# Attention scores from two fp32 parts per operand in half of TensorE's rows, with even and odd query tiles on opposite halves

### What does this kernel compute?

```python
x = x + 0.5 * ffn(layernorm(x))          # FFT, (128,128) complex weights, inverse FFT, bias
latent = layernorm(x) @ Wc_down
q = (latent @ Wq_up).reshape(B, T, 16, 8)
k, v = split(latent @ Wkv_up)            # 8 columns each
att = einsum('bthd,bsd->bhts', q, k) / sqrt(8)
att = softmax(where(causal, att, -inf))
x = x + einsum('bhts,bsd->bthd', att, v).reshape(B, T, 128) @ Wc_proj
x = x + 0.5 * ffn(layernorm(x))
```

### Which lines change?

Queries and keys are split in two parts that are rounded to the fp32r type instead of three in bf16. The four products of parts take 32 rows of the contraction; a 33rd row of zeros against ones is added in sweep 1, and in sweep 2 two more rows hold the two parts of the maximum. Queries and keys are stored twice: query tiles with an even index use partitions 0 to 63, those with an odd index partitions 64 to 127. Sweep 1 alternates between the two kinds of tile; sweep 2 takes one query tile of all four heads (4 x 128 columns) against one key tile at a time instead of one head with up to 512 queries. The causal mask is added by two matmuls of 64 rows per tile, for all heads of it at once. The planner keeps a time for each half of the rows, and a charge where the engine turns from halves to whole.

```diff
@@ -15,10 +15,17 @@
 GH = 4
 GROUPS = HEADS // GH
 UNITS = B * GROUPS
-PARTS = 3
+PARTS = 2
 ROWS = PARTS * PARTS * HD
-ROWS_MAX = ROWS + PARTS
-ROWS_ALL = 96
+ROWS_S1 = ROWS + 1
+ROWS_S2 = ROWS_S1 + PARTS
+SIDES = 2
+HALF = P // SIDES
+QW = BLK // SIDES
+QT = TILES // SIDES
+MAXIMA = PARTS * GH * TILES // SIDES
+PLACED = (0, 2, 1, 3)
+Q_STORED = 16 * SIDES * PARTS
 NT = T // P
 PROBS = 4
 SLOTS = 4
...
+def alternating(tiles):
+
+    sides = [[t for t in tiles if t[0] % SIDES == g] for g in range(SIDES)]
+    sides.sort(key=len)
+    out = []
+    for pair in itertools.zip_longest(sides[1], sides[0]):
+        out += [t for t in pair if t is not None]
+    return out
+
+
+FIRST_HALF = alternating([t for t in sweep1_tiles() if t[0] < NT // 2])
+S1 = FIRST_HALF + alternating([t for t in sweep1_tiles() if t[0] >= NT // 2])
 N1 = len(S1)
-N1_HALF = sum(t[0] < NT // 2 for t in S1)
...
-        out += [(s, h, per) for h in range(0, GH, per)]
-    return out
+    return [(s, t) for s, (_, u, c, ki, w, first) in enumerate(GROUP) for t in range(first // P, TILES)]
 
 
...
+    def on_pe(self, took):
+
+        self.pe = max(self.pe, *self.side_free) + TURN + took
+        self.side_free = [self.pe + TURN] * SIDES
+
+    def on_side(self, g, took, last):
+
+        self.side_free[g] = max(self.pe, self.side_free[g]) + took
+        self.pe = max(self.pe, self.side_free[g] - last)
+        return self.side_free[g]
+
     def on_dve(self, ready, took):
         self.dve = max(self.dve, ready) + took
...
     def run_pv(self):
         s = self.n_pv
-        self.pe += .25
+        self.on_pe(.05)
         for i in (s, s + 1):
             self.items.append(("pv", i))
             self.pe += GROUP[i][4] / 600 + .01
             self.pv_end[i] = self.pe
+        self.side_free = [self.pe + TURN] * SIDES
         self.n_pv += 2
         n, u, c, ki, w, first = GROUP[s + 1]
...
             def load_half(u, c):
 
-                src = q_dram[u // GROUPS, c, u % GROUPS]
-                sp.dma_start(q_sb[0:ROWS, u % SLOTS, c, :, :].rearrange("p h t -> p (h t)"),
-                             src.rearrange("a (d h) t -> (a d) (h t)", h=GH).unsqueeze(0)
-                             .broadcast_to([PARTS, PARTS * HD, GH * BLK])).then_inc(q_loaded[u % SLOTS][c], 16)
+                for g in range(SIDES):
+                    src = q_dram[u // GROUPS, c, u % GROUPS, g]
+                    dst = q_sb[HALF * g:HALF * g + ROWS, u % SLOTS, c, :, :].rearrange("p h t -> p (h t)")
+                    sp.dma_start(dst.bitcast(f32),
+                                 src.rearrange("a (d h) t -> (a d) (h t)", h=GH).unsqueeze(0)
+                                 .broadcast_to([PARTS, PARTS * HD, GH * QW])
+                                 ).then_inc(q_loaded[u % SLOTS][c], 16)
...
             def sweep1(n, u, t):
 
                 tb, lo, width, h0, heads, diagonal = S1[t]
-                b, slot = u // GROUPS, u % SLOTS
-                queries, at = q_sb[0:ROWS, slot, tb // TILES, :, :], P * (tb % TILES)
+                b, slot, g = u // GROUPS, u % SLOTS, HALF * (tb % SIDES)
+                queries, at = q_sb[g:g + ROWS_S1, slot, tb // TILES, :, :], P * (tb % TILES // SIDES)
                 if t == 0:
                     if u == 0:
-                        pe.wait_ge(q_direct, 16 * PARTS * PARTS)
...
-                ps = s1p[n % 3]
+                ps = s1p[n % 3][:, 0:heads * width].rearrange("p (e w) -> p e w", e=heads)
                 for e in range(heads):
-                    last = mm(ps[:, e * width:(e + 1) * width], queries[:, h0 + e, at:at + P],
-                              k_sb[0:ROWS, b, lo:lo + width], start=True, stop=not diagonal)
-                    if diagonal:
-                        last = mm(ps[:, (e + 1) * width - P:(e + 1) * width], causal16[:, :],
-                                  ident16[:, :], start=False, stop=True)
+                    last = mm(ps[:, e, :], queries[:, h0 + e, at:at + P], k_sb[g:g + ROWS_S1, b, lo:lo + width],
+                              start=(e == 0), stop=not diagonal)
+                if diagonal:
+                    for half in range(SIDES):
+                        key = width - P + HALF * half
+                        last = mm(ps[:, :, key:key + HALF], mask16[g:g + HALF, SIDES + half, :],
+                                  mask16[g:g + HALF, 0, 0:HALF].unsqueeze(1).broadcast_to([HALF, heads, HALF]),
+                                  start=False, stop=(half == 1))
                 last.then_inc(s1_ready, 1)
 
...
             def scores(n):
-                s, h0, per = ST[n]
+                s, t = ST[n]
                 _, u, c, ki, w, first = GROUP[s]
-                b, slot = u // GROUPS, u % SLOTS
-                if ki == 0 and h0 == 0:
+                b, slot, g = u // GROUPS, u % SLOTS, HALF * (t % SIDES)
+                at = P * (t // SIDES)
+                if ki == 0 and t == 0:
                     pe.wait_ge(max_loaded[slot], max_count(u, c))
                 exp_until(n - 2)
-                ps = st[n % 3]
-                for e in range(per):
-                    last = mm(ps[:, e * w:(e + 1) * w], k_sb[0:ROWS_MAX, b, P * ki:P * ki + P],
-                              q_sb[0:ROWS_MAX, slot, c, h0 + e, first:BLK],
-                              start=True, stop=ki < 4 * c)
-                    if ki >= 4 * c:
-                        last = mm(ps[:, e * w:e * w + P], ident16[:, :], causal16[:, :],
-                                  start=False, stop=True)
+                diagonal = TILES * c + t == ki
+                ps = st[n % 3][:, :].rearrange("p (h t) -> p h t", h=GH)
+                last = mm(ps, k_sb[g:g + ROWS_S2, b, P * ki:P * ki + P], q_sb[g:g + ROWS_S2, slot, c, :, at:at + P],
+                          start=True, stop=not diagonal)
+                if diagonal:
+                    for half in range(SIDES):
+                        seen_by = HALF * (half + 1)
+                        last = mm(ps[:, :, 0:seen_by], mask16[g:g + HALF, half, :],
+                                  mask16[g:g + HALF, SIDES + half, 0:seen_by].unsqueeze(1)
+                                  .broadcast_to([HALF, GH, seen_by]), start=False, stop=(half == 1))
                 last.then_inc(st_ready, 1)
 
             def warm(n):
 
                 exp_until(n - 2)
+                g = HALF * (ST[min(n, len(ST) - 1)][1] % SIDES)
                 for e in range(WARM_FILL):
-                    mm(st[n % 3][:, e * P:(e + 1) * P], ident16[:, :], ident16[:, :], start=True, stop=True)
+                    mm(st[n % 3][:, e * P:(e + 1) * P], mask16[g:g + HALF, 0, :], mask16[g:g + HALF, 0, :],
+                       start=True, stop=True)
 
             def values(s):
...
+                    at = P * t - GROUP[s][5]
+                    if at == 0 and s >= PROBS:
                         act.wait_ge(pv_done, s - PROBS + 1)
                     act.wait_ge(st_ready, n + 1)
                     nc.scalar.activation(
-                        probs[:, s % PROBS, h0:h0 + per, 0:w],
-                        st[n % 3][:, 0:per * w].rearrange("p (e w) -> p e w", e=per),
+                        probs[:, s % PROBS, :, at:at + P], st[n % 3][:, :].rearrange("p (h t) -> p h t", h=GH),
                         ACT.Exp, scale=SCALE).then_inc(exp_done, 1)
                 elif item[0] == "take":
                     last = max(s for s, g in enumerate(GROUP) if g[0] == item[1])
...
                     dot(misc_free[at])
                 elif name == "q":
-
                     dve.wait_ge(q1_ready, seen(q1_ready))
-                    linked(v.tensor_tensor(q_rest[m][:, :], bank_[:, :], q_parts[m][:, 0, :], ALU.subtract))
-                    second = v.tensor_copy(q_parts[m][:, 1, :], q_rest[m][:, :])
-                    if key == 0:
-                        linked(second)
-                        dot(q2_first)
-                        v.tensor_tensor(q_parts[m][:, 2, :], q_rest[m][:, :], q_parts[m][:, 1, :],
-                                        ALU.subtract).then_inc(q_ready, 1)
-                    else:
-                        second.then_inc(q2_ready, 1)
+                    v.tensor_tensor(q_parts[m][:, 1, :, :].rearrange("p g t -> p (g t)"), bank_[:, :],
+                                    q_parts[m][:, 0, :, :].rearrange("p g t -> p (g t)"), ALU.subtract
+                                    ).then_inc(q_ready, 1)
```

More of the change, by code:

```diff
@@ L44, in constants @@
     c[:, C_NSIN:C_NSIN + P] = -np.sin(turn)
-    c[:, C_CAUSAL:C_CAUSAL + P] = np.where(j[:, None] > j[None, :], HIDE, 0.0)
+    causal = np.where(j[:, None] > j[None, :], HIDE, 0.0)
+    for half in range(SIDES):
+        for n, rows in enumerate((np.eye(P), causal)):
+            at = C_MASK + P * (SIDES * n + half)
+            c[:, at:at + P] = np.tile(rows[HALF * half:HALF * (half + 1)], (SIDES, 1))
     return c.astype(np.float32)
@@ L210, in run_job @@
         self.items.append(("job", name, key))
[L211 removed]
```

(106 more changed lines are left out.)

152 lines of the change are left out of this document (69 added, 83 removed).

### What did one profiled run look like?

The page is one execution under the profiler, slowest core; times in us unless marked ns, Lnnn a source line. Parts: engine busy times, 40 slices in busy tenths (PEclk is TensorE's granted clock), DMA queues, the critical chain, the costliest instruction groups (busy, mean ns, idle before and its releaser), DMA issues.

```text
span 606.1 us, 13190 instructions
## 1 busy us (share of the span) xinstructions
PE 578.7 (95%) x5101; PEld 325.6 (54%) x5101; DVE 477.9 (79%) x1186; ACT 383.4 (63%) x834; POOL 106.7 (18%) x383
## 2 busy tenths in 40 slices
PE   7867999999999999999999999999999999999998
PEld 6754664645454555555464645555555545553347
DVE  3747698988899899997989899988788979874113
ACT  2323227685677487785778685867585776767851
POOL 4203031020021242210212314100003030101200
PEclk7769599999999999999999999999999999998999
DMA  6011101000100110011000110111000100000000
GB/s 182 4 60 55 80 18 46 3 21 21 68 23 21 30 40 21 19 49 40 22 21 21 48 38 4 38 49 40 6 38 3 38 3 18 3 2 2 18 1 19
DMA packets 16977, 18.67 MB, mean 31 GB/s; under 512 B 2427, under 2 KB 14555, under 8 KB 16915
## 3 DMA queue, kind: packets, MB, share of 16 engines
q1 hardware_dynamic: 16243, 17.47, 8.7%
q10 hardware_dynamic: 672, 0.36, 0.2%
HBM read 11.90 MB, written 5.24 MB: 28 GB/s over the span
## 4 chain that ended last, share of the span: by engine, by line
PE 84%; ACT 7%; DVE 5%; issue 2%; DMA 1%; POOL 0%; ACTq 0%; SPq 0%; DVEq 0%
PE o_ps L774 22%; PE s1p L724 21%; PE st L748 20%; PE st L752 5%; PE s1p L727 5%; PE misc L655 4%; ACT probs L868 4%; PE st L760 2%; PE misc L650 2%; ACT z L850 2%; DVE mx_pair L1037 1%; PE misc L685 1%; DMA wkv<-in_w_kv 1%; DVE mx L1037 1%; ACTq L826 0%
## 5 line engine op out<-in xcount | busy, mean ns | idle before, releaser
L868 ACT ACTIVATE probs<-st 128x512 f32<-128x512 f32 (+2 forms) x640 | 311.5, 565 | 146.7 <-PE st L752 99.8
L1037 DVE TENSOR_REDUCE mx_pair<-s1p 128x1 f32<-128x512 f32 (+3 forms) x432 | 261.1, 660 | 40.8 <-PE s1p L724 25.2
L724 PE MATMUL s1p<-k_sb,q_sb 72*128 72x512 bf16 (+3 forms) x768 | 226.0, 334 | 4.2 <-issue 3.1
L748 PE MATMUL st<-q_sb,k_sb 75*128 75x512 bf16 (+3 forms) x768 | 221.3, 330 | 4.5 <-ACT probs L868 2.2
L774 PE MATMUL o_ps<-probs,v_sb 128*32 128x512 f32 (+3 forms) x1536 | 145.0, 495 | 0.0
L1037 DVE TENSOR_REDUCE mx<-s1p 128x2 f32<-128x256 f32 (+2 forms) x192 | 104.2, 594 | 22.5 <-PE s1p L727 21.4
L724 PEld LDWEIGHTS s1p<-k_sb,q_sb 72*128 72x128 bf16 x768 | 74.9, 100 | 81.6 <-DVE mx_pair L1037 25.2
L748 PEld LDWEIGHTS st<-q_sb,k_sb 75*128 75x128 bf16 x768 | 74.1, 98 | 73.6 <-ACT probs L868 28.6
L752 PE MATMUL st<-causal,ident 128*128 128x128 bf16 x512 | 102.5, 221 | 0.0
L727 PE MATMUL s1p<-ident,causal 128*128 128x128 bf16 x512 | 101.8, 223 | 0.0
L774 PEld LDWEIGHTS o_ps<-probs,v_sb 128*32 128x32 f32 x1536 | 40.2, 109 | 68.3 <-issue 60.3
(11 more groups left out here) (115 smaller groups left out, 366.5 us busy)
## 6 DMA issues: line engine op xcount, KB each, us to landing
q_sb<-q_parts_dram SPq DMA_DIRECT2D x31, 288.0 KB
q_parts_dram<-q_parts SPq DMA_DIRECT2D x24, 128.0 KB
x_sb<-in_x SPq DMA_DIRECT2D x8, 256.0 KB, 4.6
out<-out_sb SPq DMA_DIRECT2D x8, 256.0 KB, 2.3
q_sb<-mT SPq DMA_DIRECT2D x14, 24.0 KB
const<-in_consts SPq DMA_DIRECT2D x1, 320.0 KB, 5.0
q_sb<-q_parts SPq DMA_DIRECT2D x5, 32.0 KB
q_sb<-q_parts ACTq DMA_DIRECT2D x4, 32.0 KB
```

Source lines behind the costliest of these rows:

```text
L724: last = mm(ps[:, e * width:(e + 1) * width], queries[:, h0 + e, at:at + P], k_sb[0:ROWS, b, lo:lo + width], start=True, stop=not diagonal)
L748: last = mm(ps[:, e * w:(e + 1) * w], k_sb[0:ROWS_MAX, b, P * ki:P * ki + P], q_sb[0:ROWS_MAX, slot, c, h0 + e, first:BLK], start=True, st ...
L868: nc.scalar.activation(probs[:, s % PROBS, h0:h0 + per, 0:w], st[n % 3][:, 0:per * w].rearrange("p (e w) -> p e w", e=per), ACT.Exp, scale ...
L1037: v.tensor_reduce(dst, s1p[n % 3][:, 0:heads * width].rearrange("p (e w) -> p e w", e=heads), axis=AX.X, op=ALU.max, negate=True).then_inc ...
```

### How long did it take before?

| | |
|---|---|
| time, median of 3 runs | 604.93 us (604.57 to 605.65) |
| profiled execution | 606.1 us span, 13190 instructions |
| TensorE (PE) busy | 578.7 us (95%) |
| VectorE (DVE) busy | 477.9 us (79%) |
| ScalarE (ACT) busy | 383.4 us (63%) |
| GpSimd (POOL) busy | 106.7 us (18%) |
| chain that ended last | PE 84%, ACT 7%, DVE 5%, issue 2% |

### Faster or slower?

The kernel now needs 20.6% more time.

| | before | after |
|---|---|---|
| time, median | 605.29 us | 738.86 us |
| ratio of the times | | 1.206 (95% interval 1.197 to 1.214) |
| profiled execution, span | 606.1 us | 747.0 us |

The granted clock is the mean clock that TensorE was given, as a share of the full one.

A forecast was written before the change was run, and what follows sets the result against it. TensorE bounds the middle; with scores halved, VectorE would bound it at about 417 us instead of 455, saving 38, plus 3 in the next 45 us and 2 at the end: 605 less 43 is 562 us, range 538 to 592.

The forecast's parts named there:

- a pass over fp32r columns costs no more than one over bf16: Score matmuls on TensorE: condition, with halves side by side, for about 310 us falling towards 155 us.
- the scores' time falls by half: Score and mask matmuls on TensorE: row halves side by side take about 310 us towards 155 us.
- 105 were to be freed: TensorE: about 105 us freed by halving the scores, after 14 us of wider mask and some 33 us of turns.
- the step from freed TensorE time to VectorE at 95%: Middle, 45 to 500 us: VectorE becomes the bound, 400 us less 4 at 95% busy, about 417 us, saving 38.
- A wait of VectorE for TensorE: Middle of the kernel: VectorE's idle time is mostly a wait for sweep 1's matmuls; 400 of 455 us busy.
- The way to a slower kernel that the prediction named: Halves don't overlap or fp32r columns stream at half rate; 310 us stay, mask and turns added: about 640 us; slower 0.17.
- The turns between halves and whole rows: TensorE, 96 pairs of value groups: two turns each of about 0.17 us, some 33 us.

### Why was the prediction wrong?

The prediction was 562 us; the kernel took 739. It had read TensorE as the bound of the middle (446 of 455 us busy) and reckoned that two halves of its rows side by side, 0 to 63 and 64 to 127, would halve some 310 us of scores, so that VectorE, at 95% busy, would set the pace. That the middle hangs on TensorE was right, and so was that the halves can run side by side: an odd and an even tile's matmuls start within 3 ns of each other. Four steps were not.

**The main cause: two costs that were not in the sum, the clock and the fp32r weight loads.** With bf16 instead of fp32r and 64 rows per half instead of 33 or 35, the same order of work in the same halves took 604.5 us, 0.995 of the time before, where the change took 1.206 times. Each alone leaves part of the loss (ratio to the kernel before, granted clock):

| scores | bf16 | fp32r |
|---|---|---|
| 128 rows, one at a time | 1.032, clock 0.97 | 1.150, clock 0.97 |
| 64 rows in each half, side by side | 0.995, clock 0.93 to 0.96 | 1.103, clock 0.89 to 0.90 |
| 33 or 35 rows in each half, side by side | 1.077, clock 0.84 to 0.86 | 1.206, clock 0.80 to 0.81 (the change) |

Read down the table, running side by side over 64 rows each gives 0.04 to 0.05 of the time before, 22 to 28 us, net of a somewhat lower clock; using few rows of each half takes 0.08 to 0.10, 50 to 62 us, more than twice what it gave. Read across, the type costs 0.11 to 0.13, 65 to 78 us.

**The step "a pass over fp32r columns costs no more than one over bf16" failed, by the weight loads.** It is true of the columns: over whole rows, 512 columns of fp32r followed each other at 0.22 to 0.23 us, nearly as bf16 did. It isn't true of a matmul with its weights: an fp32r load of 128 columns took 0.18 us at the full clock, a bf16 load 0.10. Where the load starts only with its matmul, a pair of 512-column matmuls in the halves took 0.34 us in fp32r and 0.23 in bf16, a gain of about a fifth over two matmuls one after the other (0.44 us) and not of half. Where the loads ran ahead, the next matmul on the same half came after 0.24 us in fp32r too, but at the full clock that was so for only 68 of 401 such matmuls. The price isn't one of the halves: over whole rows, one at a time, the matmuls that started with their load took 0.32 us, the others 0.23, and fp32r cost 71 us. An estimate from these figures: 722 of the 1344 score matmuls there started with their load, and at 0.09 us each that is 65 us. Why so many loads don't come ahead stays open. The Trainium skill, page "TensorE: Matmul & The Clock Gate", section "Weight-path perf modes — Fast Weight Load (FWL) and DoubleRow", says that the fast weight load is on for 128 weights of a type other than FP32; the loads of 0.10 and 0.18 us agree, if fp32r counts there as FP32.

**The clock was taken as given.** The kernel before had 0.96 to 1.00 in the middle and the sum never asked whether it would stay. It fell to a mean of 0.80 (0.776 in the profiled execution). Over 128 rows, one at a time, TensorE was busy 94% of the span and the clock 0.970; with 33 or 35 rows, all on one half and so also one at a time, it was busy 98% and the clock 0.616, and the kernel took 1018 to 1046 us. So the clock didn't fall for idle time. Filling up each half's 33 or 35 rows to 64, nearly all of them with zeros, brought it from 0.80 to 0.90, with no instruction and no column more on TensorE. The exponential's scale was a thousandth there, so that other values went through the products; the run on one half had that scale too, and the lowest clock. The number of rows isn't the whole of it: the kernel before had 72 or 75 rows in its scores, one at a time, and 0.97 to 0.98. The fall hits everything on TensorE: two groups of products with the values, which the change leaves alone, took 3.64 us where they had taken 1.92.

**The step "the scores' time falls by half" failed as well.** Where two matmuls do start together the pair is as fast as forecast, but they often don't. An estimate for 64 rows per half in bf16, from the starts in the trace and 0.42 ns a column (a 512-column matmul every 0.216 us over whole rows), twice that at half the clock: the matmuls in halves stream 364 us of columns within 267 us, so about half of this work had a matmul on the other half beside it. Over whole rows the same count gives none. With 64 rows in bf16 TensorE's busy time was 548 us, 31 less than the 579 of the kernel before, where 105 were to be freed.

**And the step from freed TensorE time to VectorE at 95% failed.** With both costs taken away, at a clock of 0.98 in the stretch from 350 to 500 us, VectorE was busy 90%, before 88%; from 45 to 500 us it did 399 us of work, before 400. The kernel gained 0.5%, where 43 us, 7%, had been forecast. The order and shapes cost 3% of their own. A wait of VectorE for TensorE was read as a shortage of TensorE's time; 57 us of its maxima's waits for sweep 1, before 61, stayed when the scores came in pairs. TensorE in turn waited more: its loads for the scores idled 126 us for VectorE and ScalarE to be done with a PSUM bank, before 63. Whether that comes of the fixed order of the work or of the three PSUM banks of each sweep stays open; neither was varied.

The way to a slower kernel that the prediction named, halves that don't overlap or columns at half the rate, at 640 us, isn't what happened: they overlap in part, and the columns keep their rate. The turns between halves and whole rows, priced at 0.17 us each and 33 us in all, cost next to nothing. In bf16 at the full clock the first product with the values starts 93 ns after the last columns of the scores with halves and 96 ns without, and the way back takes 258 and 259 ns (medians of 83 to 94 cases, reckoned alike from the last matmul's start and 0.42 ns a column). In fp32r the changed kernel and the one over whole rows differ by 1 ns each way.

### What carries over to other kernels?

Before a matmul is cut to fewer rows, ask what the granted clock will be: on this kernel 33 or 35 rows in each half cost more through the clock than running two halves side by side gave, and padding the contraction with rows of zeros bought much of it back. Price a change of type by the pair of load and matmul, and not by the columns alone: a longer load costs wherever it doesn't start ahead of its matmul. Count two halves as side by side only where both have work that is free to start. And when the bounding engine is made faster, don't turn its saving into another engine's busy share: look at how the two hand work over.

### What did the runs show of the hardware?

- TensorE's granted clock fell with fewer rows in use, and not for idle time: 0.970 at 94% busy with 128 rows, 0.616 at 98% busy with 33 or 35 rows; side by side in fp32r, 0.80 with 33 or 35 rows and 0.90 with 64, although nearly all the added rows held zeros. In the halves the type counted too: in bf16 it was 0.84 to 0.86 and 0.93 to 0.96.
- Matmuls on opposite halves of the rows started 3 to 10 ns apart and ran at once; at the full clock a pair of 512 columns took 0.22 to 0.23 us in bf16. In fp32r it took 0.34 us where the loads started with it and 0.23 where they had run ahead.
- Going from matmuls on halves of the rows to products over all 128 and back cost no more than between two kinds over all 128: 93 against 96 ns, and 258 against 259 ns.
- In bf16 a matmul followed one on the same half after 0.22 to 0.23 us with a weight load of its own in between, and in fp32r after 0.23 to 0.24 us where the load had started early, so that load is hidden. The page "TensorE: Matmul & The Clock Gate" of the Trainium skill, section "Part 3: Packing small matmuls — row/col tiling", says that a load overlaps matmuls in flight only where the row group differs; here the measurement decides otherwise.
